# Order of the last down products, and where one chunk's residual sum is made, at the end of a two-layer kernel

## The edit

TensorE now does one chunk (not two) of the unit before the last ahead of the last unit's products 3 and 4. Then come chunks 1 and 2 of that unit, chunks 0, 1 and 2 of the last unit, and at the end chunk 3 of both. Chunk 1's residual sum leaves VectorE: ScalarE copies its bank to `hid`, and GpSimd adds `hid` to the residual, ahead of its first `rstd_of`. Chunks are normalised in the order 0, 2, 1, 3 (`LN_ORDER`). VectorE takes each chunk's moments right after its sum. For chunk 3, GpSimd no longer makes a shift: two of its four operations are left.

```diff
         def order(s):
-            return range(CPH) if s == len(STAGES) - 1 else LN_ORDER
+            return LN_ORDER
...
 # GpSimd, rstd_of
+                last = n == len(STAGES) * CPH - 1
+                if not last:
+                    wait(pool, act_ln_rdy, CPH * s)
+                    pool.tensor_scalar(shift[:, t:t + 1], mv[:, t, 0:1], -1.0, None, ALU.mult)\
+                        .then_inc(minus_mean, 1)
                 pool.wait_ge(ve_rdy, n + 1)
                 pool.tensor_tensor(rstd[:, t:t + 1], rstd[:, t:t + 1], half_neg[:, :], ALU.pow)\
                     .then_inc(rstd_rdy, 1)
+                if last:
+                    return
...
+            n = STAGES[-1][2] * CPH + 1
+            pool.wait_ge(last_copied, 1)
+            pool.tensor_tensor(resid[:, n, :], resid[:, n, :], hid[:, :], ALU.add).then_inc(last_joined, 1)
             for i in range(CPH):
                 rstd_of(len(STAGES) - 1, i)
...
 # TensorE
-                    down(u - 1, 0, CPH if u < UNITS - 1 else CPH // 2)
+                    down(u - 1, 0, CPH if u < UNITS - 1 else 1)
...
-            down(UNITS - 2, CPH // 2, CPH)
-            down(UNITS - 1, 0, CPH)
+            down(UNITS - 2, 1, CPH - 1)
+            down(UNITS - 1, 0, CPH - 1)
+            down(UNITS - 2, CPH - 1, CPH)
+            down(UNITS - 1, CPH - 1, CPH)
...
 # ScalarE
+            act.wait_ge(acc_ps, (len(STAGES) - 1) * (CPH - 1) + 2)
+            act.activation(hid[:, :], B_ACC[1][:, :], ACT.Copy).then_inc(last_copied, 1)
             for t in range(CPH - 1):
                 ln_apply(len(STAGES) - 1, t)
...
 # VectorE, moments: chunk 1 of the last stage waits for last_joined
             join(s, 0)
-            for t in range(CPH):
-                if t + 1 < CPH:
-                    join(s, t + 1)
-                moments(s, t)
+            moments(s, 0)
+            join(s, 2)
+            moments(s, 1)
+            moments(s, 2)
+            join(s, CPH - 1)
+            moments(s, CPH - 1)
             ln_last(s, CPH - 1)
```

More of the change, by code:

```diff
@@ L260, in build @@
             sem, ("acc_ps", "acc_free", "bn_rdy", "mv_rdy", "ve_rdy", "rstd_rdy", "ln_rdy", "lt_ps", "lt_hi", "lt_lo"))
+        last_copied, last_joined = sem("last_copied"), sem("last_joined")
         minus_mean, shift_rdy, act_ln_rdy = sem("minus_mean"), sem("shift_rdy"), sem("act_ln_rdy")
@@ L472, in rstd_of @@
                     .then_inc(ve_rdy, 1)
-                wait(pool, act_ln_rdy, CPH * s)
-                pool.tensor_scalar(shift[:, t:t + 1], mv[:, t, 0:1], -1.0, None, ALU.mult)\
-                    .then_inc(minus_mean, 1)
+                last = n == len(STAGES) * CPH - 1
[3 more added lines that the diff above has]
+                        .then_inc(minus_mean, 1)
                 pool.wait_ge(ve_rdy, n + 1)
@@ L1247, in _ @@
             g_round(UNITS - 1)
+            act.wait_ge(acc_ps, (len(STAGES) - 1) * (CPH - 1) + 2)
+            act.wait_ge(hx_rdy, NCH)
+            act.wait_ge(h2_rdy, NCH)
+            act.activation(hid[:, :], B_ACC[1][:, :], ACT.Copy).then_inc(last_copied, 1)
             for t in range(CPH - 1):
@@ L1593, in moments @@
                 t, count = order(s)[i], s * CPH + i + 1
-                dve.wait_ge(acc_free, s * CPH + max(order(s)[:i + 1]) + 1)
+                if s < len(STAGES) - 1:
+                    dve.wait_ge(acc_free, s * CPH + max(order(s)[:i + 1]) + 1)
+                elif t == 1:
+                    dve.wait_ge(last_joined, 1)
+                else:
+                    dve.wait_ge(acc_free, s * CPH + (1, 0, 2, 3)[t])
                 dve.bn_stats(bn[:, t, :], resid[:, STAGES[s][2] * CPH + t, :]).then_inc(bn_rdy, 1)
```

## The computation

```python
x = layernorm(x + attn_block(x))       # mamba2 mixer and gated MLP, F = 1792
x = layernorm(x + ffn(x))              # the end of the kernel, F = 1376

def ffn(x):                            # x: 1024 tokens x 512, float32
    up = x @ W_up.T
    gate = silu(x @ W_gate.T)
    return gate * up @ W_down.T        # "down"

def layernorm(x, eps=1e-5):            # over the 512 features, no weights
    m, v = mean(x), var(x)
    return (x - m) / sqrt(v + eps)
```

## Baseline

| | before |
|---|---|
| time, median of 3 runs | 554.22 us (552.89 to 554.77) |
| the profiled execution: time / span | 554.11 us / 552.4 us |
| TensorE matmul busy | 531.0 us, 96% |
| VectorE busy | 445.1 us, 81% |
| ScalarE busy | 330.6 us, 60% |
| GpSimd busy | 126.0 us, 23% |
| chain that ended last | PE 87%, DVE 5%, POOL 4%, issue 2%, ACT 2% |

### One profiled run, no edit

One profiled execution on the slowest core, in us unless ns is written; L12 is line 12 of the kernel. 1 busy time (PEld: TensorE's weight loads), 2 busy tenths in 40 slices (PEclk: granted clock), 3 DMA queues, 4 the chain that ended last, 5 costly groups with the idle time before them and its releaser, 6 DMA issues.

```text
span 552.4 us, 8848 instructions
## 1 busy us (share of the span) xinstructions
PE 531.0 (96%) x3282; PEld 466.7 (84%) x3282; DVE 445.1 (81%) x630; ACT 330.6 (60%) x521; POOL 126.0 (23%) x199
## 2 busy tenths in 40 slices
PE   8999996999899999999999999999999999999993
PEld 7786675776688899999999999999999988999982
DVE  4896869587678889977997899879978998978855
ACT  5778755645555555665458656665586665575642
POOL 4889484357210000000050000000500000230003
PEclk9999999899999999999999999999999999999998
DMA  7233020300310342233333222333332224322502
GB/s 264 82 114 116 3 93 0 115 1 0 115 39 0 125 150 81 104 115 115 116 114 115 77 61 92 116 116 116 114 115 88 89 81 148 113 85 74 204 2 76
DMA packets 12861, 51.72 MB, mean 94 GB/s; under 512 B 1681, under 2 KB 1681, under 8 KB 9746
## 3 DMA queue, kind: packets, MB, share of 16 engines
q1 hardware_dynamic: 12818, 51.16, 26.9%
HBM read 49.05 MB, written 2.10 MB: 93 GB/s over the span
## 4 chain that ended last, share of the span: by engine, by line
PE 87%; DVE 5%; POOL 4%; issue 2%; ACT 2%; POOLq 0%; DVEq 0%; ACTq 0%
PE bank L520 26%; PE bank L522 26%; PE bank L521 26%; PE bank L527 2%; DVE xbc L1294 2%; PE bank L676 1%; PE bank L633 1%; PE bank L637 1%; PE bank L623 1%; POOL dv L417 1%; POOL dv L424 1%; PE bank L619 1%; PE bank L613 1%; PE bank L643 0%; POOL dv L423 0%
## 5 line engine op out<-in xcount | busy, mean ns | idle before, releaser
L471 POOL TENSOR_SCALAR rstd<-mv 128x1 f32<-128x1 f32 x16 | 6.2, 389 | 359.1 <-DVE mv L1597 358.1
L520 PE MATMUL bank<-t_hi,pair_hi 128*128 128x256 f32 x276 | 78.1, 283 | 2.2 <-issue 0.9
L522 PE MATMUL bank<-t_hi,pair_lo 128*128 128x256 f32 x276 | 77.4, 280 | 0.0
L521 PE MATMUL bank<-t_lo,pair_hi 128*128 128x256 f32 x276 | 77.3, 280 | 0.0
L520 PE MATMUL bank<-down_hi,g_hl 128*128 128x512 f32 x196 | 76.8, 392 | 0.1
L522 PE MATMUL bank<-down_hi,g_hl 128*128 128x512 f32 x196 | 76.7, 392 | 0.0
L521 PE MATMUL bank<-down_lo,g_hl 128*128 128x512 f32 x196 | 76.7, 391 | 0.0
L520 PE MATMUL bank<-act_hi,pair_hi 128*128 128x512 f32 (+1 forms) x204 | 73.5, 360 | 0.0
L522 PE MATMUL bank<-act_hi,pair_lo 128*128 128x512 f32 (+1 forms) x204 | 70.1, 344 | 0.0
L521 PE MATMUL bank<-act_lo,pair_hi 128*128 128x512 f32 (+1 forms) x204 | 69.9, 343 | 0.0
L1021 ACT ACTIVATE down_hi<-down_raw 128x1024 fp32r<-128x1024 f32 (+1 forms) x23 | 24.0, 1042 | 71.4 <-PE bank L522 71.4
(11 more groups left out here) (194 smaller groups left out, 1370.8 us busy)
## 6 DMA issues: line engine op xcount, KB each, us to landing
raw<-in_units SPq DMA_DIRECT2D x24, 1024.0 KB, 4.7
down_raw<-in_downs SPq DMA_DIRECT2D x22, 512.0 KB, 3.3
pair_raw<-in_pairs SPq DMA_DIRECT2D x14, 512.0 KB, 3.3
resid<-in_x SPq DMA_DIRECT2D x8, 256.0 KB, 5.2
down_raw<-in_firsts_w SPq DMA_DIRECT2D x8, 256.0 KB, 3.3
out<-resid SPq DMA_DIRECT2D x8, 256.0 KB, 3.3
ln_b<-in_ln SPq DMA_DIRECT2D x1, 256.0 KB, 4.2
down_raw<-in_downs SPq DMA_DIRECT2D x1, 256.0 KB, 2.9
```

The source lines that it names most:

```text
L471: pool.tensor_scalar(rstd[:, t:t + 1], mv[:, t, 1:2], EPS, None, ALU.add)\
L520: pe.matmul(dst, w_hi, m_hi, start=start, stop=False, skip_group_check=shared)
L521: pe.matmul(dst, w_hi, m_lo, start=False, stop=False, skip_group_check=shared)
L522: return pe.matmul(dst, w_lo, m_hi, start=False, stop=stop, skip_group_check=shared)
```

## Timing with the edit

The edit hardly moved the run time (-0.24%).

The kernel takes 552.94 us (median of 22 runs, 551.11 to 554.95) against 554.36 us before (median of 22, 552.52 to 555.37). The ratio is 0.9976, interval 0.9964 to 0.9987: 1.3 us less (0.7 to 2.0).

The account below looks back on a forecast made before the run. The prediction took GpSimd to bound the end after the last matmul. An earlier GpSimd start (-0.9 us) and a shorter last round (-0.2 us) summed to -1.1 us, giving 553.1 us, range 552.0 to 554.3.

Parts of the forecast that it names:

- The main cause: After the last matmul GpSimd, not TensorE, bounds the end; the time moves by GpSimd's start plus what its last round loses.
- Earlier first chunk, 1.4 us: Last unit: six matmuls go behind products 3 and 4, so chunk 0 is finished near 540.2 instead of 541.6.
- GpSimd's start, 0.9 us earlier: GpSimd's rounds begin after ScalarE's copy (0.60 us) and its own addition (1.29 us), near 543.0, 0.9 us before 543.92.
- The shift left out, 0.2 us: GpSimd's last round: without the shift the power starts about 0.3 instead of 0.48 us after it, saving another 0.2 us.
- The sum, 1.1 us: Whole kernel: -0.9 from GpSimd's start and -0.2 from its last round give -1.1 us, 0.2%.
- the likeliest case of the forecast: Whole kernel: time within 0.3% of before, chance 0.66.
- most of the earlier start: Ahead of GpSimd's rounds: most of the gain from the earlier start is spent on GpSimd's own addition.
- Chunk 3's moments: At the end, by VectorE's new order, ready about 545.5, ahead of GpSimd's round for chunk 3 at 547.4.
- The feared slower case: GpSimd's addition beside VectorE takes three times 1.29 us: start near 545.6, time 555.7 us; over 0.3% slower 0.09.

## Review

### Why the prediction was right, and where it was off

**The main cause.** The forecast said that the end is bound by GpSimd, so that the time moves with GpSimd's start. This was right. The last chunks are held up by GpSimd, which makes 1/sqrt for one chunk after another in rounds of 1.46 us. TensorE's new order finishes the first chunk 1.4 us sooner and so lets GpSimd start sooner. With the new order alone the kernel took 552.26 us against 553.94 us (ratio 0.9968, 0.9956 to 0.9979); with everything of the change but the order it took 554.10 us and gained nothing that can be told from zero (1.0012, 0.9997 to 1.0026).

**Earlier first chunk, 1.4 us.** The forecast moved six matmuls (one chunk of the unit before the last) behind the last unit's products 3 and 4, so that the first finished chunk comes sooner by their time. Counted from the first down matmul of the unit before the last, VectorE's first residual sum came after 6.52 us instead of 7.91: 1.39 us, as forecast. With everything but the new order it stayed at 7.90.

**GpSimd's start, 0.9 us earlier, because its own addition comes first.** In the trace 0.93 us: ScalarE's copy took 0.60 us, the addition 1.30 us, and chunk 0's moments lay ready for 1.1 us. With the whole change but this sum back on VectorE, GpSimd started another 1.03 us earlier, the last power ended 0.84 us earlier, and the kernel took 551.42 us against 553.94 before (0.9962, 0.9948 to 0.9977). The whole change's 0.9976 (0.9964 to 0.9987) overlaps that interval. So that the part of the change that takes a sum from VectorE works against its reordering is shown by the traces, one of each kernel, and not by the times alone.

**A part inside the start.** The change also takes chunk 0's moments before the next sum. The two kernels with four sums on VectorE differ at GpSimd's start by this: with the new order alone it is at 8.82 us, with the moments right behind each sum at 8.24, 0.58 us earlier. So, by the traces, the start is 1.38 us earlier through TensorE's order, 0.58 earlier through VectorE's, and 1.03 later through the addition: 0.93 us earlier in all. VectorE's order has a price too: moments right behind their own sum come every 1.53 us, against 1.40 where a sum stands between, and that is slower than GpSimd's 1.46.

**The shift left out, 0.2 us.** From GpSimd's last small addition to the power it is 0.31 us instead of 0.48: 0.17 us, read from the two traces. This part was not run by itself.

**The sum, 1.1 us.** The trace gives 1.09 us, the timed ratio 1.3 us with an interval of 0.7 to 2.0. At 0.24% it stayed within 0.3%, the likeliest case of the forecast, though the interval (0.13% to 0.36%) reaches beyond it. The two terms of the sum measured 0.93 and 0.17 us; that the trace meets their total to 0.01 us is partly luck, as their small errors (0.93 for 0.9, 0.17 for 0.2) cancel.

**Where it was off.** The forecast said that most of the earlier start would be spent on GpSimd's addition. At the start this holds, barely: 1.03 of the 1.96 us by which GpSimd starts earlier than before when the sum is back on VectorE. At the end of the last power it is 0.84 of 1.93 us, under half, since without the addition GpSimd waits for moments that come every 1.53 us. Chunk 3's moments were put near 545.5 us in the time of the trace before and came at 545.89 - 0.15 = 545.74: VectorE now takes the moments of the chunk that it has just summed, and starts them 0.04 us after that sum's end (542.66 against 541.95 + 0.67), where before it started another chunk's 0.08 us ahead of it (544.34 against 543.75 + 0.67):

```profile
543.75 0.67 DVE L1589 TENSOR_TENSOR resid<-bank,resid 128x512 f32<-128x512 f32 x1
544.34 0.68 DVE L1595 BATCH_NORM_STATS2 bn<-resid 128x6 f32<-128x512 f32 x1
```

With 1.66 us to spare this cost nothing in the whole change.

**The feared slower case.** An addition three times as long beside VectorE's work did not occur: 1.30 us, against a median of 1.29 us for eight such additions earlier in the kernel. VectorE's work on whole chunks beside it read one SBUF tensor each (moments), or one and a PSUM bank (sums), and took as long as after it (sum 0.67 and moments 0.69 us, against 0.67 and 0.66 to 0.69). The Trainium skill, "SBUF — State Buffer", section "Who interferes with whom", says that a VectorE instruction with at most one SBUF input, outside the two-port modes, does not contend with GpSimd; these times agree. The addition's 1.30 us alone would not show it. Seven of the eight earlier additions ran beside a VectorE operation that reads two SBUF tensors and begins after the addition: it took 1.09 to 1.78 us instead of 0.74 and ended 0.54 to 0.56 us after the addition each time, while the additions took 1.27 to 1.32 us. So in this kernel it was VectorE that lost time to such an overlap, and not the addition. The lines from the kernel before show the first addition, that operation beside it, and the same operation later with no addition beside it:

```profile
83.67 1.29 POOL L503 TENSOR_TENSOR resid<-resid,hid 128x512 f32<-128x512 f32 x1
83.73 1.77 DVE L1369 SCALAR_TENSOR_TENSOR normed<-hid,rms,ln_b 128x512 f32<-128x512 f32 x1 [5.09 <-POOL rms L384]
109.67 0.74 DVE L1369 SCALAR_TENSOR_TENSOR normed<-hid,rms,ln_b 128x512 f32<-128x512 f32 x1
```

### What to carry to other kernels

Before work is moved off an engine, ask which engine the chain of waits ends on in that stage, and not which is busiest over the span: VectorE was busy 81% and GpSimd 23%, but at the end GpSimd was the one without slack, and the sum cost 1.30 us there, after a copy of 0.60 us on ScalarE, against 0.67 us on VectorE. The Trainium skill, "GPSIMD Engine Reference", section "Engine selection", puts elementwise work with two inputs on VectorE, as GpSimd is about 2 times slower; the ratio here is 1.9 (1.30 against 0.67 us, with one of VectorE's two inputs in PSUM). When a change has parts, run the parts: by the traces this one's 1.1 us less was a gain of 1.4 us from TensorE's order and two smaller gains, with a loss of 0.8 us at the end from the moved sum inside it.

### What was not expected

The work ahead of the change varies between executions by as much as the change is worth: the first down matmul of the unit before the last began at 532.62 to 533.87 us in the five profiled runs (one of each kernel), with the same instructions ahead of it. The times of the unchanged kernel alone spread over more (552.52 to 555.37 us in 22 runs). Spans of single runs (552.4, 551.5, 550.8, 552.0, 549.4 us) are therefore no measure of a 1 us change; distances from an untouched point are. A part of the spread is there early: VectorE's first sum into `hid` began at 75.36 to 76.85 us in the five traces. What makes it vary stays open.
